# Ten spare rows in each product of layer 0, and one rest product for both halves of a tile

## The chip, the cores and the metric

One core of a Trainium2 chip runs the kernel. The metric is the device time of one execution in microseconds (us). The engines that matter here are TensorE (PE in the profile, PEld for its weight loads), VectorE (DVE), ScalarE (ACT), GpSimd (POOL), and SyncE (SP), which issues most of the DMAs.

## The reference, cut to what matters

A table look-up gives 39 fields of 16 numbers for each of 2048 samples. Two interaction layers and a small dense head follow. The change is in layer 0.

```python
def _cin_layer(h, h0, W, b):
    z = jnp.einsum('bhd,bmd->bhmd', h, h0)         # all products of two fields
    z = z.reshape(z.shape[0], -1, z.shape[-1])
    y = jnp.einsum('oc,bcd->bod', W, z) + b[None, :, None]
    return jax.nn.relu(y)
h0 = x                                             # (2048, 39, 16)
y0 = _cin_layer(h0, h0, W0, b0)                    # layer 0: 39*39 products, 128 outputs
next_hidden, direct0 = (y0[:, :64, :], y0[:, 64:, :])
direct1 = _cin_layer(next_hidden, h0, W1, b1)      # layer 1: 64*39 products, 128 outputs
result = jnp.sum(jnp.concatenate([direct0, direct1], axis=1), axis=-1)
```

In layer 0 both factors are x, so 39*40/2 = 780 different products are enough; the weights of (h, m) and (m, h) are added beforehand.

## The kernel before, in words

**Tiling.** 2048 samples make 16 tiles of 128. The 16 numbers of a field are split in two halves of 8, so a half has 128*8 = 1024 columns, two PSUM banks of 512. For each half of each tile, layer 0 and then layer 1 are computed. The order on PE and DVE is, for tile i of the loop: layer 0 of the odd half of tile i, layer 1 of its even half, layer 0 of the even half of tile i+1, layer 1 of the odd half of tile i.

**Units.** DVE multiplies two tiles of field rows (`form`, L1078), which gives a unit of 1, 2 or 3 products side by side. Units go through a ring of six slots (`unit_ring`, NUNIT = 6). PE multiplies each product of 128 rows and 512 columns with 128 columns of weights and adds into PSUM (`plain`, L635). Half of the units of layer 1 are split in a high and a low part by ACT (`highs1`, L914) and DVE (L1120), and PE makes three short passes with them (`split`, L645). A float32 product of `plain` is two instructions on PE in the profile.

**Layer 0.** Five tiles of x (`x_tiles`, NX = 5) hold the 39 fields shifted, three rows for each field, 117 rows in all. Tiles 0, 1, 2 times tiles 3, 4 make six products (UNITS0), which give 702 of the 780. Seven spare rows (117 to 123) in tiles 0, 3 and 4 give 14 more in two of the six. The 64 that are left come from a rest product (`left_tiles`, LEFT): its partitions 0 to 63 belong to the first bank, 64 to 127 to the second, so that DVE forms it with one instruction of 512 columns (`form_left`, L1062), and PE takes it as two products of 64 rows, one for each bank (`left_part`, L624). This is done in both halves. In a half, DVE makes five instructions for layer 0: four of 3*512 columns and the rest product.

**Waits.** DVE waits for the DMAs of its operands (`arrived`) and for a free slot (`slot_free`): the unit six places earlier has been used. PE waits for the unit, and ahead of each layer for the evacuation of its PSUM tile by ACT (`evacuate0`, `evacuate1`). ACT's `evacuate0` writes `hidden`, which SP's `load_t` spreads to `t_tiles` for layer 1.

**Queues.** SP issues in the order of `tile(i)`: `load_x(i+1, 0)`, `load_t(i, 1)`, `load_s(i, 1)`, `load_x(i+1, 1)`, `load_t(i+1, 0)`, `load_s(i+1, 0)`. A `load_x` makes 12 DMAs: five of x (L450), three of spare rows (L449), four for the rest product (L452). For the first tile, ACT issues the spare rows (L896) and the rest product's DMAs (L900). The second half of the first tile has rooms of its own (`spare_head`, `spare_right`, `spare_lefts`). POOL gathers the table rows, 39 indirect DMAs for a tile; PE transposes them (`next_x`, L575).

## Time and profile before

| | |
|---|---|
| median of 3 runs | 1509.35 us (1508.3 to 1510.29) |
| the profiled execution | 1508.24 us, of which the span of its instructions is 1506.4 us |
| PE busy | 1457.5 us, 97% of the span |
| DVE busy | 1418.0 us, 94% |
| ACT, POOL busy | 551.6 us (37%), 976.5 us (65%) |
| DMA | 266.01 MB, mean 177 GB/s |
| mean granted TensorE clock | 0.991 of full speed |

The share of busy time is a mean over the whole span. Idle time of an engine is given ahead of the group of instructions that it came before, with what ended it. Matmuls overlap, so the mean duration of one is longer than the distance from one start to the next; distances between starts are what add up. The span has a beginning (to about 60 us), 16 tiles, and a dense head at the end (from about 1452 us).

### The profile page before, as it was taken

The page shows a single profiled execution, that of the slowest core. Times are in us where ns is not written, and L with a number is a line of the kernel's source. Part 1 is how long each engine was busy: PE and PEld are TensorE (multiplying, and loading weights), DVE is VectorE, ACT ScalarE, POOL GpSimd, SP SyncE. Part 2 cuts the span into 40 slices and gives each one's busy share as a digit, 9 for nine tenths or more (in the row PEclk, how much of TensorE's full clock was granted, in tenths as well). Part 3 has the DMA queues.
Part 4 walks back from the last instruction along what each step waited for, and adds up shares of the span by engine and source line. Part 5 has one row for each costly group of instructions (what it writes and reads, how often), then busy time and mean ns, then how long its engine had stood idle before and what let it go on. Part 6 is the DMA issues. An engine that isn't in the chain of part 4 may idle for free.

```text
span 1506.4 us, 15762 instructions
## 1 busy us (share of the span) xinstructions
PE 1457.5 (97%) x4750; PEld 820.4 (54%) x4750; DVE 1418.0 (94%) x1027; ACT 551.6 (37%) x462; POOL 976.5 (65%) x624
## 2 busy tenths in 40 slices
PE   5699899999999999999999999999999999999999
PEld 3254455555555555555555555555555555555567
DVE  7297799999999999999999999999999999999973
ACT  2033233434342433333433334334333343434345
POOL 7788888888888885898888888888858600000000
PEclk9899899999999999999999999999999999999999
DMA  3888978887878897777878898787878877675500
GB/s 114 190 203 191 221 161 209 196 194 181 182 192 189 188 209 192 195 190 171 187 183 196 192 204 198 174 196 186 195 179 195 208 191 202 163 192 122 133 1 1
DMA packets 112136, 266.01 MB, mean 177 GB/s; under 512 B 20677, under 2 KB 46741, under 8 KB 112089
## 3 DMA queue, kind: packets, MB, share of 16 engines
q1 hardware_dynamic: 91168, 259.42, 70.0%
q0 software_dynamic: 19840, 5.30, 4.6%
q10 hardware_dynamic: 1098, 0.91, 0.2%
q8 instruction: 17, 0.28, 0.1%
q14 instruction: 13, 0.11, 0.0%
HBM read 190.23 MB, written 8.21 MB: 132 GB/s over the span
## 4 chain that ended last, share of the span: by engine, by line
PE 71%; DVE 17%; issue 6%; DMA 3%; SPq 1%; ACT 1%; DVEq 0%; ACTq 0%
PE ps L635 44%; PE ps L645 22%; DVE unit_ring L1078 10%; DVE low_ring L1120 4%; PE ps L624 2%; DMA s_tiles<-x_rows 1%; DMA x_tiles<-x_rows 1%; DVE s_tiles L1210 1%; PE ps L765 1%; PE ps L766 1%; PE ps L767 1%; DMA t_tiles<-hidden 1%; DVE feat_a L1179 1%; DVE x_tiles L1210 1%; PE ps_x L575 0%
## 5 line engine op out<-in xcount | busy, mean ns | idle before, releaser
L552 POOL DMA_INDIRECT emb<-in_tbl,ids_ring x605 | 967.3, 1599 | 199.7 <-issue 184.1
L635 PE MATMUL ps<-unit_ring,w_sb 128*128 128x512 f32 (+1 forms) x2048 | 932.5, 596 | 8.0 <-DVE unit_ring L1078 5.9
L1078 DVE TENSOR_TENSOR unit_ring<-s_tiles,t_tiles 128x1024 f32<-128x1024 f32 (+1 forms) x512 | 738.6, 1482 | 15.9 <-DMA t_tiles<-hidden 14.1
L635 PEld LDWEIGHTS ps<-unit_ring,w_sb 128*128 128x128 f32 (+1 forms) x2048 | 384.5, 190 | 408.4 <-issue 372.2
L914 ACT ACTIVATE high_ring<-unit_ring 128x1536 fp32r<-128x1536 f32 (+1 forms) x256 | 324.8, 1272 | 504.2 <-DVE unit_ring L1078 467.8
L1120 DVE TENSOR_TENSOR low_ring<-unit_ring,high_ring 128x1536 fp32r<-128x1536 f32 (+1 forms) x256 | 379.4, 1482 | 7.8 <-ACT high_ring L914 7.8
L645 PE MATMUL ps<-high_ring,w_high 128*128 128x512 f32 x640 | 354.5, 554 | 1.9 <-DVE low_ring L1120 1.9
L645 PE MATMUL ps<-low_ring,w_high 128*128 128x512 f32 x640 | 251.8, 393 | 0.0
L645 PE MATMUL ps<-high_ring,w_low 128*128 128x512 f32 x640 | 249.3, 390 | 0.0
L1078 DVE TENSOR_TENSOR unit_ring<-x_tiles 124x1536 f32<-124x1536 f32 x124 | 209.5, 1748 | 17.6 <-DMA x_tiles<-x_rows 17.1
L645 PEld LDWEIGHTS ps<-high_ring,w_high 128*128 128x128 f32 x640 | 120.8, 189 | 80.1 <-issue 54.6
L645 PEld LDWEIGHTS ps<-high_ring,w_low 128*128 128x128 f32 x640 | 121.0, 189 | 77.8 <-issue 60.8
L948 ACT ACTIVATE direct<-ps,small_sb 128x1024 f32<-128x1024 f32 x32 | 66.3, 2073 | 232.7 <-PE ps L645 230.3
L645 PEld LDWEIGHTS ps<-low_ring,w_high 128*128 128x128 f32 x640 | 120.1, 188 | 28.2
L932 ACT ACTIVATE hidden<-ps,small_sb 64x1024 f32<-64x1024 f32 x32 | 35.5, 1108 | 154.0 <-PE ps L624 150.1
L936 ACT ACTIVATE direct<-ps,small_sb 64x1024 f32<-64x1024 f32 x32 | 70.6, 2206 | 2.1 <-DVE direct_sums L1172 1.3
L1179 DVE TENSOR_REDUCE feat_a<-direct 128x2048 f32 (+1 forms) x16 | 36.4, 2276 | 4.9 <-ACT direct L948 4.9
L624 PE MATMUL ps<-unit_ring,w_sb 64*128 64x512 f32 x128 | 36.1, 641 | 0.0
L1247 DVE TENSOR_TENSOR low_ring<-unit_ring,high_ring 128x512 fp32r<-128x512 f32 x16 | 10.8, 690 | 21.4 <-ACT high_ring L1035 21.4
L618 PE MATMUL ps<-w_sb,ident_sb 128*128 128x512 f32 x26 | 13.9, 685 | 16.9 <-DMA x_tiles<-x_rows 14.7
L1062 DVE TENSOR_TENSOR unit_ring<-left_tiles 128x512 f32<-128x512 f32 x31 | 21.1, 682 | 4.9 <-DMA left_tiles<-x_rows 4.0
L624 PEld LDWEIGHTS ps<-unit_ring,w_sb 64*128 64x128 f32 x128 | 9.6, 184 | 24.3 <-issue 23.5
(77 smaller groups left out, 316.1 us busy)
## 6 DMA issues: line engine op xcount, KB each, us to landing
s_tiles<-x_rows SPq DMA_DIRECT2D x160, 512.0 KB, 12.3
x_tiles<-x_rows SPq DMA_DIRECT2D x155, 468.0 KB
t_tiles<-hidden SPq DMA_DIRECT2D x128, 512.0 KB, 13.8
left_tiles<-x_rows SPq DMA_DIRECT2D x120, 128.0 KB, 8.9
emb<-in_tbl,ids_ring POOLq DMA_INDIRECT x605
x_rows<-x_stage SPq DMA_DIRECT2D x15, 256.0 KB, 2.4
x_rows<-x_stage SPq DMA_DIRECT2D x15, 192.0 KB, 2.1
x_tiles<-x_rows SPq DMA_DIRECT2D x90, 28.0 KB
```

Source lines behind the costliest of these rows:

```text
L552: nc.gpsimd.indirect_dma_start(out=emb[i % EMBS][:, f * D:(f + 1) * D], out_offset=None, in_=tables[f], in_offset=bass.IndirectOffsetOnAxi ...
L624: mm = nc.tensor.matmul(acc[:, q * BANK:(q + 1) * BANK], weights[rows], unit_ring[rows, slot, 0, :], start=first, stop=last)
L635: mm = nc.tensor.matmul(acc[:, q * BANK:(q + 1) * BANK], weights[0:rows, order.index(pair), :], unit_ring[0:rows, slot, n * len(banks) + a ...
L645: mm = nc.tensor.matmul(acc[:, q * BANK:(q + 1) * BANK], weights[:, order.index(pair), :], ring[:, at + n, :], start=False, stop=(last and ...
L914: nc.scalar.activation(high_ring[:, at, :], unit_ring[:, (turn.units + formed - 1) % NUNIT, 0:len(unit), :], ACT.Copy).then_inc(highs_form ...
L932: nc.scalar.activation(hidden[0:H1, :], ps_0[h][0:H1, :], ACT.Relu, bias=b0_sb[0:H1]).then_inc(hidden_ready, 1)
L936: nc.scalar.activation(direct0[h * H1:(h + 1) * H1, :].rearrange("p (b d) -> p d b", d=DH), ps_0[h][H1:P, :].rearrange("p (d b) -> p d b", ...
L948: nc.scalar.activation(direct1[:].rearrange("p h c -> p (h c)").rearrange("p (b d) -> p d b", d=D)[:, h * DH:(h + 1) * DH, :], ps_1[:].rea ...
L1078: nc.vector.tensor_tensor(out[:, 0:len(unit) * len(banks), :], operand(left, [a for a, _ in unit]), operand(right, [b for _, b in unit]), ...
L1120: nc.vector.tensor_tensor(low_ring[0:rows, at, :], whole.pop(0), high_ring[0:rows, at, :].bitcast(F32), ALU.subtract).then_inc(lows_formed, 1)
L1179: nc.vector.tensor_reduce(feat_a[:, bass.ds(i * P, P)], direct1[:].rearrange("p h c -> p (h c)").rearrange("p (b d) -> p b d", d=D), AX_X, ...
L1210: nc.vector.tensor_tensor(one_hot[m][:, g, :, :], number.broadcast_to([HOT_ROWS, chunks, P]), counts.unsqueeze(2).broadcast_to([HOT_ROWS, ...
```

## The change

The six products of layer 0 now have ten spare rows each (117 to 126, in steps of two fields), in all five tiles of x, which give 60 more of the 780. The rest, 18, fits into 32 rows. The rest product is cut in four groups of 32 partitions: two halves times two banks. It is loaded and formed once for a tile, with layer 0 of the even half. PE takes it there as four products of 32 rows, into the four banks of both PSUM tiles: as the last addition to `ps_0[0]` and as the first to `ps_0[1]`, where the odd half's layer 0 goes on adding later. Before that PE waits for the evacuation of `ps_0[1]` (a hook one step ahead of the end).

The odd half has no rest product. So that the count of units stays, its last unit of three products is cut: [(0, 4), (1, 4)] and [(2, 4)]. Its five DVE instructions are two of 3*512 columns, two of 2*512 and one of 1*1024.

`load_x` makes 18 DMAs for the even half (five of x, five of 10 spare rows, eight of 32 partitions for the rest product) and 10 for the odd half. The rooms for the second half's rest product and a clearing of spare rows by DVE in the beginning are dropped.

```diff
-SPARE = F - LEFT_ROWS
-SPARE_FROM = {0: LEFT_ROWS, 3: (LEFT_ROWS + LEFT_SHIFTS[0]) % F, 4: (LEFT_ROWS + LEFT_SHIFTS[1]) % F}
+LEFT_PARTS = [(h, q) for h in range(HALVES) for q in range(NBANK)]
+LEFT_ROWS = P // len(LEFT_PARTS)
+SPARE, SPARE_STEP = 10, 2
+SPARE_FROM = {0: 19, 1: 20, 2: 21, 3: 0, 4: 1}
...
-UNITS0 = [[(0, 3), (1, 3), (2, 3)], [(0, 4), (1, 4), (2, 4)], [LEFT]]
+UNITS0 = ([[(0, 3), (1, 3), (2, 3)], [(0, 4), (1, 4), (2, 4)], [LEFT]],
+          [[(0, 3), (1, 3), (2, 3)], [(0, 4), (1, 4)], [(2, 4)]])
...
                 for j in X_ORDER:
-                    if j in SPARE_FROM:
-                        sp.dma_start(head_tiles[P0:ROWS0, j, :], spares[j]).then_inc(x_loaded[j], 16)
                     sp.dma_start(x_tiles[:, j, :], views[j]).then_inc(x_loaded[j], 16)
-                for side, q, view in lefts:
-                    sp.dma_start(left_tiles[q * HALF:(q + 1) * HALF, side, :], view).then_inc(left_loaded, 16)
+                    sp.dma_start(head_tiles[P0:ROWS0, j, :], spares[j]).then_inc(x_loaded[j], 16)
+                for n, side, view in lefts:
+                    sp.dma_start(left_tiles[left_rows(n), side, :], view).then_inc(left_loaded, 16)
...
-            def left_part(acc, slot, first, last):
+            def left_part(slot):
                 weights = w0_sb[:, PLAIN0.index(LEFT), :]
-                for q in range(NBANK):
-                    rows = slice(q * HALF, (q + 1) * HALF)
-                    mm = nc.tensor.matmul(acc[:, q * BANK:(q + 1) * BANK], weights[rows], unit_ring[rows, slot, 0, :],
-                                          start=first, stop=last)
+                for n, (h, q) in enumerate(LEFT_PARTS):
+                    rows = left_rows(n)
+                    mm = nc.tensor.matmul(ps_0[h][:, q * BANK:(q + 1) * BANK], weights[rows], unit_ring[rows, slot, 0, :],
+                                          start=(h == 1), stop=(h == 0))
                 mm.then_inc(plains_used, 1)
...
-            def layer0(i, turn, h):
-                layer(ps_0[h], STEPS0, ROWS0, (w0_sb, None, None), (PLAIN0, None), before(i, turn), turn)
+            def layer0(i, turn, h, evacuated=None):
+                def right_half_free():
+                    if evacuated is not None:
+                        pe.wait_ge(l0_evacuated, evacuated)
+                layer(ps_0[h], STEPS0[h], ROWS0, (w0_sb, None, None), (PLAIN0, None), before(i, turn), turn,
+                      hook=right_half_free if h == 0 else None, hook_at=len(STEPS0[h]) - 2, begun_before=(h == 1))
...
             def layer0_odd(i, turn=L0_ODD):
-                if not (isinstance(i, int) and i == 0):
-                    pe.wait_ge(l0_evacuated, i * HALVES)
                 layer0(i, turn, 1)
...
-            nc.vector.memset(spare_head[P0 // 32 * 32:P, first:last + 1, :], 0.0).then_inc(feat_zeroed, 1)
             nc.vector.memset(feat_b[0:H1, :], 0.0).then_inc(feat_zeroed, 1)
```

## Rows read from the trace of the kernel before

**Rows 1.** The page's first part: span, then busy time of two engines.
```profile
span 1506.4 us, 15762 instructions
PE 1457.5 (97%) x4750; PEld 820.4 (54%) x4750; DVE 1418.0 (94%) x1027; ACT 551.6 (37%) x462; POOL 976.5 (65%) x624
```

**Rows 2.** Busy time by windows: stretch and length, PE, PEld, DVE, ACT, POOL, clock, DMA.
```profile
605.17:690.75 85.58, 85.58 (x263) 47.74 (x262) 85.52 (x62) 32.01 (x25) 80.61 (x14) 1.00 0.77 187
```

**Rows 3.** Timeline of DVE over one tile: start, length, line, operands, count.
```profile
607.20 0.68 DVE L1062 TENSOR_TENSOR unit_ring<-left_tiles 128x512 f32<-128x512 f32 x1
...
630.02 3.48 DVE L1078 TENSOR_TENSOR unit_ring<-s_tiles,t_tiles 128x1024 f32<-128x1024 f32 x3
633.43 1.21 DVE L1120 TENSOR_TENSOR low_ring<-unit_ring,high_ring 128x1024 fp32r<-128x1024 f32 x1
...
637.97 3.47 DVE L1078 TENSOR_TENSOR unit_ring<-s_tiles,t_tiles 128x1024 f32<-128x1024 f32 x3
...
644.77 6.75 DVE L1078 TENSOR_TENSOR unit_ring<-x_tiles 124x1536 f32<-124x1536 f32 x4
651.45 0.68 DVE L1062 TENSOR_TENSOR unit_ring<-left_tiles 128x512 f32<-128x512 f32 x1
652.05 5.08 DVE L1078 TENSOR_TENSOR unit_ring<-s_tiles,t_tiles 128x1536 f32<-128x1536 f32 x3
...
692.81 0.68 DVE L1062 TENSOR_TENSOR unit_ring<-left_tiles 128x512 f32<-128x512 f32 x1
```

**Rows 4.** Timeline of PE and PEld around a rest product, from several narrow windows.
```profile
611.73 4.45 PE L635 MATMUL ps<-unit_ring,w_sb 124*128 124x512 f32 x10
615.59 0.59 PE L635 MATMUL ps<-unit_ring,w_sb 124*128 124x512 f32 x1
616.11 0.19 PEld L624 LDWEIGHTS ps<-unit_ring,w_sb 64*128 64x128 f32 x2 [0.76 <-issue]
616.11 0.30 PEld L624 LDWEIGHTS ps<-unit_ring,w_sb 64*128 64x128 f32 x4 [0.76 <-issue]
616.11 0.70 PE L624 MATMUL ps<-unit_ring,w_sb 64*128 64x512 f32 x2
617.17 2.84 PE L635 MATMUL ps<-unit_ring,w_sb 128*128 128x512 f32 x6
...
621.90 2.73 PE L635 MATMUL ps<-unit_ring,w_sb 128*128 128x512 f32 x6
...
642.03 1.88 PE L635 MATMUL ps<-unit_ring,w_sb 128*128 128x512 f32 x4
```

**Rows 5.** Timeline of PE and DVE, and one window, where tile 2 is transposed.
```profile
162.11 1.30 PE L575 MATMUL ps_x<-ident_sb,emb 128*128 128x128 f32 x5 [7.09 <-issue]
183.01 1.76 DVE L1078 TENSOR_TENSOR unit_ring<-s_tiles,t_tiles 128x1536 f32<-128x1536 f32 x1 [0.82 <-PE ps L635]
162.00:167.30 5.30, 5.19 (x11) 3.06 (x12) 2.05 (x2) 1.71 (x3) 4.18 (x4) 0.50 0.91 249
```

**Rows 6.** Timeline of the first tile's layer 0.
```profile
53.85 6.76 DVE L1078 TENSOR_TENSOR unit_ring<-x_tiles 124x1536 f32<-124x1536 f32 x4 [17.15 <-DMA x_tiles<-x_rows]
64.63 0.69 DVE L1062 TENSOR_TENSOR unit_ring<-left_tiles 128x512 f32<-128x512 f32 x1 [4.01 <-DMA left_tiles<-x_rows]
66.17 1.13 PE L624 MATMUL ps<-unit_ring,w_sb 64*128 64x512 f32 x4
```

**Rows 7.** Timeline of DVE in the last tile.
```profile
1421.94 1.76 DVE L1120 TENSOR_TENSOR low_ring<-unit_ring,high_ring 128x1536 fp32r<-128x1536 f32 x1 [1.52 <-ACT high_ring L914]
```

**Rows 8.** SP's timeline, the chain of waits and DVE's timeline at a later tile.
```profile
1130.48 0.32 SPq L449 DMA_DIRECT2D x_tiles<-x_rows  x1
...
1132.04 2.81 SPq L452 DMA_DIRECT2D left_tiles<-x_rows  x4
1144.32 15.38 DMA s_tiles<-x_rows
1165.79 3.41 DVE L1078 TENSOR_TENSOR unit_ring<-s_tiles,t_tiles 128x1536 f32<-128x1536 f32 x2
```

More of the change, by code:

```diff
@@ L127, in steps_of @@
             for n, unit in enumerate(units) if n not in split_at]
-STEPS0, STEPS1 = steps_of(UNITS0, SPLIT_AT0), steps_of(UNITS1, SPLIT_AT1)
+STEPS0 = [steps_of(units, SPLIT_AT0) for units in UNITS0]
+STEPS1 = steps_of(UNITS1, SPLIT_AT1)
 def parts(unit):
@@ L441, in load_x @@
                 views = [x_view(i, h, j) for j in range(NX)]
-                spares = {j: spare_view(i, h, j) for j in SPARE_FROM}
-                lefts = [(side, q, left_view(i, h, side, q)) for q in reversed(range(NBANK)) for side in range(2)]
+                spares = [spare_view(i, h, j) for j in range(NX)]
+                lefts = [(n, side, left_view(i, part, side, q)) for n, (part, q) in enumerate(LEFT_PARTS)
+                         for side in range(2)] if h == 0 else []
                 sp.wait_ge(units_formed, last_use)
@@ L472, in load_second_x @@
             def load_second_x():
-                for q in range(NBANK):
-                    for side in range(2):
-                        sp.dma_start(spare_lefts[q * HALF:(q + 1) * HALF, side, :], left_view(0, 1, side, q))\
-                            .then_inc(second_left, 16)
                 for j in X_ORDER:
@@ L630, in plain @@
                 if unit == [LEFT]:
-                    left_part(acc, slot, first, last)
+                    left_part(slot)
                     return
@@ L648, in split, with layer @@
                 mm.then_inc(splits_used, 1)
-            def layer(acc, steps, rows, weights, orders, done, turn, split_first=False, hook=None, hook_at=0):
+            def layer(acc, steps, rows, weights, orders, done, turn, split_first=False, hook=None, hook_at=0, begun_before=False):
                 whole, high, low = weights
@@ L664, in plain_part @@
                         plain(acc, part[n], whole, orders[0], (turn.units + formed + n) % NUNIT, rows,
-                              step == 0, last)
+                              step == 0 and not begun_before, last)
                     def split_part(n, last):
@@ L1105, in layer @@
                         if unit == [LEFT]:
-                            form_left((turn.units + formed) % NUNIT, spare_lefts if left is spare else left_tiles)
+                            form_left((turn.units + formed) % NUNIT)
                         else:
@@ L1136, in arrived @@
                     if unit == [LEFT]:
[L1137 to L1140 removed]
+                        dve.wait_ge(left_loaded, (tile + 1) * LEFT_LANDED)
                         return
@@ L1143, in arrived, with layer1 @@
                         if second:
-                            dve.wait_ge(second_x[j], LANDED[j])
+                            dve.wait_ge(second_x[j], LANDED)
                         else:
-                            dve.wait_ge(x_loaded[j], nth * LANDED[j])
+                            dve.wait_ge(x_loaded[j], nth * LANDED)
                         waited.add(j)
                 tiles = spare if second else x_rows0
-                layer(STEPS0, ROWS0, tiles, tiles, before(i, turn), turn, previous, arrived)
-            def layer1(i, turn, h, between=(), previous=STEPS1 + STEPS0, reduce_at=REDUCE_AT):
+                layer(STEPS0[h], ROWS0, tiles, tiles, before(i, turn), turn, previous, arrived)
+            def layer1(i, turn, h, between=(), previous=None, reduce_at=REDUCE_AT):
                 waited = set()
+                if previous is None:
+                    previous = STEPS1 + STEPS0[1 - h]
                 def arrived(unit):
@@ L1198, in _ @@
             spare = spare_head[0:ROWS0]
-            first, last = (f(set(range(NX)) - set(SPARE_FROM)) for f in (min, max))
             nc.vector.memset(ones_sb, 1.0).then_inc(ones_ready, 1)
@@ L1279, in layer0_rows @@
         if (a, b) == LEFT:
-            places += [(r * len(LEFT_SHIFTS) + m, n, r, (r + shift) % F)
-                       for r in range(LEFT_ROWS) for m, shift in enumerate(LEFT_SHIFTS)]
+            places += [(r, n, r, (r // 2 * 2 + LEFT_BASE + r % 2 * LEFT_APART) % F) for r in range(LEFT_ROWS)]
             continue
@@ L1297, in layer0_rows @@
     for laid in (forward, backward):
-        laid[HALF:, PLAIN0.index(LEFT)] = laid[:HALF, PLAIN0.index(LEFT)]
+        for n in range(1, len(LEFT_PARTS)):
+            laid[n * LEFT_ROWS:(n + 1) * LEFT_ROWS, PLAIN0.index(LEFT)] = laid[:LEFT_ROWS, PLAIN0.index(LEFT)]
     assert len(seen) == F * (F + 1) // 2
```

75 lines of the change are left out of this document (34 added, 41 removed).

## The prediction

> **What bounds the kernel now.** I first read the busy times of the page: PE 97%, DVE 94% of the span [rows 1]. That makes two candidates, so the next view is the busy time by windows for one tile, from one tile's transposes to the next's. In 85.58 us PE is busy for 85.58 and DVE for 85.52 [rows 2]. Both are full. This is the main thing to see: a change that shortens one of them alone moves nothing but the idle time of that one.
>
> Are these true capacities, or does one engine merely look full because it is stretched by the other? The DVE timeline answers it. Four forms of 1536 columns start at 644.77 and the next instruction at 651.45, so one takes 1.67 us; three of 1024 take 630.02 to 633.43, 1.137 each; one of 512 takes 651.45 to 652.05, 0.60 [rows 3]. The same distances come back all through the steady part with no gap, so DVE works at its own pace; from one even rest product to the next it needs 692.81 - 607.20 = 85.61 us [rows 3]. PE has no idle time either [rows 2]. They run in step because the ring of six slots lets neither drift far: early on DVE waited for a slot [rows 5], and at the end of the even half's layer 1 PE starts on a unit that was finished 642.03 - 641.44 = 0.59 us before (the third of three forms from 637.97 with 3.47 us) [rows 3, 4]. So PE has 0.6 us of reserve there, and no more. The new period of a tile is the larger of the two engines' new sums.
>
> **The change, part by part.**
>
> PE, one rest product less. An ordinary float32 instruction follows the last after (615.59 - 611.73)/9 = 0.429 us. The rest product's first starts 616.11 - 615.59 = 0.52 after its predecessor, 0.09 more; the next ordinary one starts 617.17 - 616.11 = 1.06 later; and the six behind it take 2.84 instead of 2.73, 0.11 more [rows 4]. Together 1.26 us for one rest product; before there are two in a tile, 2.52.
>
> PE, the new group of four. No row shows 32-row groups. The nearest row is the 64-row pair: two of its instructions start at 616.11 and both are done after 0.70 us, and the next ordinary product starts 1.06 after the first, so the two products run side by side (two ordinary ones would take 4 * 0.429 = 1.72); two weight loads lie within 0.19 us and all four within 0.30, though one alone takes 0.19 or little less [rows 4]. If the four groups run side by side in the same way, x = 1.26 us, since each still passes 512 columns twice. If they ran strictly one after another, it would be 8 * 0.429 = 3.43 and the 0.20 of the edges, 3.63. If they went two by two, 2 * 1.06 + 0.20 = 2.32. A value below 1.26 is excluded by the two passes of 512 columns (0.86) and the edges and drain seen at the pair. I take 1.26, as the pair differs only in the number of groups; its four parts go to four different PSUM banks, as its two go to two. PE's period is then 85.6 - 2.52 + 1.26 = 84.35, or in general 83.1 + x.
>
> The Trainium skill has a measured case of this, which is less than ideal ("TensorE: Matmul & The Clock Gate", Part 3: Packing small matmuls): four products of K=32, N=512 packed by rows ran 3.07 times as fast as unpacked. By that, as an estimate, the group is 3.43/3.07 = 1.12 and 0.20 of edges, 1.32 us. Against the change speaks "TensorEngine Tiling (Array Packing)", Key Properties: to change the tiling mode drains the engine. The extra 0.09 and 0.11 at the pair's edges [rows 4] agree with that, and they are in the 1.26; the sum would be the same by either.
>
> DVE. An even half's layer 0 stays: four of 1.67 and one of 0.60. The odd half's goes from 4 * 1.67 + 0.60 = 7.28 to 2 * 1.67 + 3 * 1.137 = 6.75, 0.53 less [rows 3]. 127 partitions instead of 124 cost nothing: the 128-partition forms of layer 1 take the same 1.67 for 1536 columns (5.08 with the last one's tail for three) [rows 3]. DVE's period is then 85.61 - 0.53 = 85.08 us.
>
> So DVE sets the new period, 85.08, as long as x is under 1.98. PE's remaining gain (0.7 us of each tile) becomes idle time at the end of the even half's layer 1, since the reserve of 0.6 us is gone in the first tile. **The change is bought on PE, but paid out at DVE's rate.**
>
> Where this counts. Until tile 2's transposes PE follows the gathers: it sat idle for 7.09 us before 162.11 [rows 5]. What the beginning gains or loses goes into that gap. Behind it DVE is a full ring ahead and waits for PE's first units of layer 0, the last time at 183.01 [rows 5]; these units don't change. From there DVE runs free to the last tile. Layer 0 of the odd half comes in that stretch for tiles 2 to 15, 14 times: 14 * 0.53 = 7.4 us. Some short waits of DVE for slots go too, as PE frees them sooner; I allow 0.2. In the last tile DVE waits 1.52 us for ACT [rows 7], which must empty PSUM between two layers 1 that follow each other. PE reaches that point at DVE's heels already now, so I keep it.
>
> The beginning. The first tile's layer 0 waits for its rest product's DMAs: DVE 4.01 us, to 64.63; PE takes the unit at 66.17, some 0.9 after it is formed [rows 6]. ACT now issues five spare loads for three and eight rest loads for four (the same bytes in all, 8 * 64 KB), so the last may land 0 to 3 us later; less the 0.9, up to 2 us of delay. The first odd half gives 1.26 back, since PE bounds it. All of that, -1.3 to +2, lies in the gap of 7.09. The clearing that DVE drops was hidden by its wait of 17.15 us for x [rows 6].
>
> SP's queue. The even `load_x` has six DMAs more: two spares at about 0.45 with the gap between issues, and eight short rest loads for four long ones of 0.70 (2.81 for four) [rows 8], if as slow each, 2.8 more, if half as slow, 0. So +0.9 to +3.7 us, and behind it stand `load_t` and `load_s`. The third load of s landed at 1144.32 + 15.38 = 1159.7, and DVE needs it at 1165.79, a cover of 6.1 us [rows 8]. I cost it at nothing. The odd `load_x` has two fewer and 0.4 MB less. The new wait ahead of the group of four (`right_half_free`) has all of PE's later work behind it, but the evacuation that it asks for followed the odd half's layer 0, a whole layer 1 earlier (617.17 to 642.03 and longer) [rows 4]: nothing.
>
> **Sum.** Span 1506.4 - 7.4 - 0.2 = 1498.8. The profiled execution took 1508.24, 1.8 more than its span; the median of the runs is 1509.35, 1.1 above that. Forecast: 1509.35 - 7.6 = **1501.7 us**.
>
> **The rivals.**
>
> A. PE keeps the bound in part (chance 0.10). Weight loads of eight instead of four could queue: 8 * 0.19 = 1.5, the last pass and the edges 0.6, x = 2.1, period 85.2, -0.4 for 14.5 tiles: 1503.5. Two by two, x = 2.32, period 85.4, -0.2 * 14.5: 1506.5. For it: no row shows more than two groups at once. Against it: the pair's loads overlap fully [rows 4].
>
> B. Slower: the four groups run one after another (0.04). x = 3.63, PE's period 86.73, 1.1 more than now; over 14.5 tiles +16: 1525.5. It decides from x = 2.5 upward, where PE's new sum passes 85.6. Against it stands the pair.
>
> C. Slower: s comes late (0.04). If SP's delay and the transfers' together pass the cover of 6.1 us, each further us costs one in each tile; a delay of 8.1 us costs 2 * 14 - 7.6 = +20: 1530. That is over twice what the issue times give.
>
> D. The clock (0.08). After the idle time before 162.11, PE's clock was granted at 0.50 (1.2 GHz) from 162.00 to 167.30 [rows 5]. If a later beginning shortens the idle time so that the clock stays at 2.4 GHz, up to half of 5.3 us is gained: 1499.1. "TensorE: Matmul & The Clock Gate" of the Trainium skill, HAM oscillation, says that idle gaps bring the slow clock back; the row agrees, and it is how D would work.
>
> E. Nothing comes out (0.04): DVE's saving is lost in a wait that I don't see: 1509.
>
> F. PE alone is the bound and the full 1.26 a tile counts, -18: 1491 (0.02). DVE's gapless timeline excludes it, unless its forms stretch with PE's work.
>
> **Chances and range.** My forecast, within 1500 to 1503.2, has 0.68. The gather's landing before 162 shifts everything by a us either way, and the unknown x and the clock add their ends: 1498.5 to 1505.3 leaves out B, C, E, F and half of A, under 2 in 10. A measurement can tell 0.2%, 3 us. Faster by that: forecast, most of A, D, F, 0.85. Within it: the rest of A and E, 0.07. Slower: B and C, 0.08.
>
> **What would show each step.** PE's group of four: 32-row instructions, eight within about 1.1 us, and the next ordinary one 1.06 later. DVE: odd rest products gone, three forms of 1024 columns of x in 3.4 us, period 85.1, no gaps from about 183 us on. PE: a wait for DVE of some 0.7 us in each tile, at the end of the even half's layer 1, and x4750 instructions as before. The last start behind the transposes of tile 2 near 162. It is wrong if PE shows no such wait (the group costs 2 us or more), or if DVE shows waits for DMAs of s or t in the steady part.

## The result, and the profile after

| | before | after | ratio, 95% interval |
|---|---|---|---|
| four runs of each | 1509.82 us | 1498.93 us | 0.9935 [0.9923, 0.9947] |
| the changed kernel again, in the set of the experiments | 1508.92 us | 1500.49 us | 0.9947 [0.9935, 0.996] |
| the profiled execution, first set | 1508.24 us, span 1506.4 | 1498.65 us, span 1496.8 | |

The ratio and its interval are worked out from all runs of a set; they are not the quotient of the two medians, which is 0.9928 in the first row.

The forecast was 1501.7 us, a ratio of 0.9950, with the range 1498.5 to 1505.3. The changed kernel is faster, and the time lies in the range near its low end. Its span is 9.6 us shorter, 2.0 more than the 7.6 forecast. The second profile of the same kernel has a span of 1498.1 us, 8.3 shorter.

The page of the changed kernel: the busy times of its first part, three groups of its fifth part (busy, mean ns, then the idle time ahead), and one row of the DMA issues.

```profile
PE 1444.0 (96%) x4750; PEld 817.0 (55%) x4750; DVE 1408.3 (94%) x1026; ACT 552.6 (37%) x462; POOL 937.3 (63%) x624
...
L634 PE MATMUL ps<-unit_ring,w_sb 128*128 128x512 f32 (+1 forms) x2048 | 928.9, 595 | 15.6 <-DVE unit_ring L1082 13.5
...
L623 PE MATMUL ps<-unit_ring,w_sb 32*128 32x512 f32 x128 | 18.2, 640 | 0.4 <-DVE unit_ring L1064 0.4
...
left_tiles<-x_rows SPq DMA_DIRECT2D x120, 64.0 KB
```

PE has the same 4750 instructions as in [rows 1], as forecast, but is busy for 13.5 us less, and it now waits 13.5 us for units of DVE. 128 of its instructions are the new 32-row ones, eight in each of the 16 tiles.

One tile by windows, from one tile's transposes to the next's, as [rows 2] shows it of before (stretch and length, PE, PEld, DVE, ACT, POOL, clock, DMA), and then the long steady stretch:

```profile
600.05:685.18 85.13, 84.67 (x263) 47.47 (x262) 85.07 (x62) 32.09 (x25) 61.66 (x42) 1.00 0.81 189
190.00:1400.00 1210.00, 1203.88 (x3710) 674.98 (x3709) 1209.13 (x868) 452.59 (x352) 785.75 (x499) 1.00 0.78 185
```

The period is 85.13 us. PE is idle for 0.46 us of it and 6.1 us in 1210, where before it had no idle time at all; DVE is still full. Where PE waits, and how the group of four runs, is in PE's timeline (start, length, line, form, count, idle time ahead in brackets):

```profile
636.31 1.98 PE L634 MATMUL ps<-unit_ring,w_sb 128*128 128x512 f32 x4 [0.46 <-DVE unit_ring L1082]
...
652.49 0.59 PE L634 MATMUL ps<-unit_ring,w_sb 127*128 127x512 f32 x1
653.01 0.31 PEld L623 LDWEIGHTS ps<-unit_ring,w_sb 32*128 32x128 f32 x8 [0.76 <-issue]
653.02 1.14 PE L623 MATMUL ps<-unit_ring,w_sb 32*128 32x512 f32 x8
...
653.55 0.61 PE L623 MATMUL ps<-unit_ring,w_sb 32*128 32x512 f32 x4
654.09 1.12 PE L634 MATMUL ps<-unit_ring,w_sb 128*128 128x512 f32 x2
654.09 2.41 PE L634 MATMUL ps<-unit_ring,w_sb 128*128 128x512 f32 x5
```

The first 32-row instruction starts 0.53 us after its predecessor, the next ordinary one 1.07 after that; the pair of 64 rows has 0.52 and 1.06 in [rows 4]. All eight weight loads lie within 0.31 us, as the four of the pair did within 0.30. So x, which the prediction took as 1.26, is 0.10 + 1.07 + 0.10 = 1.27 (the five instructions from 654.09 on take 2.41 where five ordinary ones take 4 * 0.429 + 0.59 = 2.31). By the Trainium skill ("TensorE: Matmul & The Clock Gate", Part 3: Packing small matmuls), where four packed products ran 3.07 times as fast as unpacked, the middle of the group would take, as an estimate, 3.43/3.07 = 1.12; it took 1.07, a factor of 3.43/1.07 = 3.2, and 2.7 with the edges.

DVE's timeline: the first tile, the last two early waits for a slot, the odd half's layer 0, and the wait in the last tile.

```profile
53.61 6.76 DVE L1082 TENSOR_TENSOR unit_ring<-x_tiles 127x1536 f32<-127x1536 f32 x4 [19.26 <-DMA x_tiles<-x_rows]
65.60 0.69 DVE L1064 TENSOR_TENSOR unit_ring<-left_tiles 128x512 f32<-128x512 f32 x1 [5.22 <-DMA left_tiles<-x_rows]
...
177.69 1.80 DVE L1082 TENSOR_TENSOR unit_ring<-s_tiles,t_tiles 128x1536 f32<-128x1536 f32 x1 [1.11 <-PE ps L634]
180.27 1.76 DVE L1082 TENSOR_TENSOR unit_ring<-s_tiles,t_tiles 128x1536 f32<-128x1536 f32 x1 [0.77 <-PE ps L634]
...
680.95 6.83 DVE L1082 TENSOR_TENSOR unit_ring<-x_tiles 127x1536 f32<-127x1536 f32 x5
687.70 5.12 DVE L1082 TENSOR_TENSOR unit_ring<-s_tiles,t_tiles 128x1536 f32<-128x1536 f32 x3
...
1412.31 1.76 DVE L1124 TENSOR_TENSOR low_ring<-unit_ring,high_ring 128x1536 fp32r<-128x1536 f32 x1 [1.51 <-ACT high_ring L916]
```

The odd half's layer 0 takes 687.70 - 680.95 = 6.75 us, as forecast, against 7.28. The rest product's loads come 1.0 us later than in [rows 6] (65.60, 64.63), and the tail wait is kept (1.51, [rows 7] has 1.52). But the three forms behind layer 0 take 5.12 us on the timeline, and [rows 3] has 5.08 for the same three: a little of DVE's gain is missing there. That turned out to matter.

The difference of the spans splits at the end of DVE's last early wait for a slot, at 183.01 before [rows 5]:

| | span | that wait ends | from there to the end |
|---|---|---|---|
| before | 1506.4 | 183.01 | 1323.4 |
| after | 1496.8 | 180.27 | 1316.5 |
| after, second profile | 1498.1 | 181.57 | 1316.5 |

Of the 9.6 us, 6.9 come from the steady part, the same in both profiles (14 tiles of 85.62 - 85.13 = 0.49). The other 2.7, or 1.4 in the second profile, come from the beginning, for which the forecast had given nothing. The two misses, 0.7 us too much for the steady part and 1.4 to 2.7 too little for the beginning, cancel in part. Two questions follow: what sets 85.13, and what moved the beginning.

### The profile page after: what moved, and what is told of

It reads as the page before. It is cut to its first block, busy times and chain, and to the rows that moved or that the text cites. A ratio compares the mean times of both kernels' runs of the same rounds, so it can differ in the third digit from the quotient of the medians.

```text
span 1496.8 us, 15889 instructions
## 1 busy us (share of the span) xinstructions
PE 1444.0 (96%) x4750; PEld 817.0 (55%) x4750; DVE 1408.3 (94%) x1026; ACT 552.6 (37%) x462; POOL 937.3 (63%) x624
## 4 chain that ended last, share of the span: by engine, by line
DVE 40%; PE 22%; issue 22%; SPq 7%; DMA 7%; ACT 2%; DVEq 1%; ACTq 0%
DVE unit_ring L1082 26%; PE ps L634 12%; DVE low_ring L1124 9%; PE ps L644 6%; DMA s_tiles<-x_rows 4%; SPq L488 2%; DVE feat_a L1182 2%; SPq L499 1%; SPq L452 1%; SPq L455 1%; ACT high_ring L916 1%; DVE direct_sums L1175 1%; DMA x_rows<-x_stage 1%; PE ps L768 1%; DVE s_tiles L1212 1%
## 5 line engine op out<-in xcount | busy, mean ns | idle before, releaser
L550 POOL DMA_INDIRECT emb<-in_tbl,ids_ring x605 | 928.1, 1534 | 194.8 <-issue 184.3
L634 PE MATMUL ps<-unit_ring,w_sb 128*128 128x512 f32 (+1 forms) x2048 | 928.9, 595 | 15.6 <-DVE unit_ring L1082 13.5
L1082 DVE TENSOR_TENSOR unit_ring<-x_tiles 127x1536 f32<-127x1536 f32 (+1 forms) x139 | 210.5, 1576 | 19.3 <-DMA x_tiles<-x_rows 19.3
L563 POOL DMA_DIRECT2D ids_ring<-in_ids x15 | 9.0, 599 | 54.6 <-PE ps_x L573 52.4
L616 PE MATMUL ps<-w_sb,ident_sb 128*128 128x512 f32 x26 | 13.9, 687 | 14.3 <-DMA x_tiles<-x_rows 12.2
L1175 DVE TENSOR_REDUCE direct_sums<-direct 128x128 f32<-128x1024 f32 x16 | 19.3, 1209 | 0.0
L623 PE MATMUL ps<-unit_ring,w_sb 32*128 32x512 f32 x128 | 18.2, 640 | 0.4 <-DVE unit_ring L1064 0.4
```

The source lines that it names most:

```text
L550: nc.gpsimd.indirect_dma_start(out=emb[i % EMBS][:, f * D:(f + 1) * D], out_offset=None, in_=tables[f], in_offset=bass.IndirectOffsetOnAxi ...
L634: mm = nc.tensor.matmul(acc[:, q * BANK:(q + 1) * BANK], weights[0:rows, order.index(pair), :], unit_ring[0:rows, slot, n * len(banks) + a ...
L1082: nc.vector.tensor_tensor(out[:, 0:len(unit) * len(banks), :], operand(left, [a for a, _ in unit]), operand(right, [b for _, b in unit]), ...
L1175: nc.vector.tensor_reduce(direct0_sums[:], direct0[:].rearrange("p (b d) -> p b d", d=DH), AX_X, ALU.add).then_inc(sums0, 1)
```

## The experiments on the steady part

**The changed kernel again**, for the scatter.

> The changed kernel once more, beside the experiments on it. Every theory: 1499, ratio to before 0.9935 (9.8 us less). My working gives 7.6 of that; the 2 us more, if they come back, belong to the stretch ahead of tile 2, where the two profiles differ by 2.7 us at the last of DVE's waits for PE's slots (180.27 for 183.01).

It measured 1500.49, 0.9947 [0.9935, 0.996]: the same steady part to 0.1 us, and a beginning 1.3 us longer. What differs between executions lies ahead of 183 us.

**DVE's saving given back.** One more multiplication of 512 columns in each odd layer 0.

```diff
+                            if unit == [(2, 4)]:
+                                nc.vector.tensor_tensor(slot[:, 2, :], left[:, 0, 0:BANK], left[:, 1, 0:BANK], ALU.mult)
                             form(slot, granule, left, right)
```

> The changed kernel, with the 0.60 us of DVE put back that the rest product took in the odd half: a form of 512 columns into the third, unused bank of the last unit's slot. PE and the DMAs are those of the changed kernel. Theory (DVE sets the period): 14 times 0.60 = 8.4 us more, 1507.3, ratio 0.999. Rival (the gain is PE's 1.26 us a tile, cut by something else): no change, 1499. Rival (the gain comes from 4.6 MB less of transfers): 1499.

It measured 1507.16, 0.999 [0.9981, 0.9998]: the expected 1507.3, and nearly the whole gain is gone, though PE still has its 1.26 us a tile. One tile by windows:

```profile
600.00:685.68 85.68, 84.68 (x262) 47.52 (x262) 85.62 (x63) 32.07 (x25) 75.38 (x11) 1.00 0.71 184
```

PE is idle for 1.00 us of a tile and DVE sets the pace. The period is 85.08 + 0.60 = 85.68, exactly DVE's sum; it rose by 0.55 only, as though 0.05 us of each tile in the changed kernel were not DVE's own work.

**PE's reserve used up in two doses.** One or two more ordinary products (0.86 us each) on the last unit of the odd layer 0; the diff is that of one, the other has `range(2)`.

```diff
+                if unit == [(2, 4)]:
+                    for _ in range(1):
+                        nc.tensor.matmul(acc[:, 0:BANK], weights[0:rows, order.index((2, 4)), :],
+                                         unit_ring[0:rows, slot, 0, :], start=False, stop=False)
                 for n, pair in enumerate(unit):
```

> The changed kernel, with one of its 128-row products repeated in the odd half (two instructions, 0.86 us of PE a tile), so that the output isn't the reference's. Theory: PE has 0.7 to 0.8 us to spare in each tile, so nearly all of it is hidden: 0 to 2 us more, 1499 to 1501. Rival (PE sets the period): 0.86 times 15 = 13 us more, 1512.

> The same with the product repeated twice (1.72 us of PE a tile; the output isn't the reference's). Theory: past the spare 0.75, the rest counts in full: 0.95 times 14.5 = 14 us more, 1513, so the step from one repeat to two is 12 to 13 us where the first cost 0 to 2. Rival (PE sets the period): 26 us more, 1525, both steps alike.

One measured 1502.75, 0.9957 [0.9943, 0.9971], 2.3 above the changed kernel and above the 1501 that I had as its upper end; two 1512.71, 1.0029 [1.0017, 1.0041], 12.2 above it. So the second dose cost 10 us where the first cost 2.3: the curve has a knee, inside the first dose. (I expected 12 to 13 for the second. The steady part gives that, 14 * 0.84; the beginning of the one profiled execution with two is 1.9 us shorter than with one.) With two, a window of 86 us and DVE's timeline show:

```profile
600.00:686.00 86.00, 86.00 (x267) 48.35 (x265) 85.11 (x62) 31.99 (x25) 65.99 (x43) 1.00 0.78 187
```

```profile
352.12 1.76 DVE L1086 TENSOR_TENSOR unit_ring<-s_tiles,t_tiles 128x1536 f32<-128x1536 f32 x1 [0.82 <-PE ps L638]
```

PE is full and DVE waits 0.82 us for a slot in every tile. Most periods are 86.10 (DVE's waits end at 610.43 and 696.52, for example), so PE's own sum in the changed kernel is 86.10 - 1.72 = 84.38, and with one dose 85.24; that kernel's mean period is 85.26. The forecast for PE was 84.35. The knee lies at 85.13 - 84.38 = 0.75 us of added work, so the largest harmless x is 1.27 + 0.75 = 2.02, and the prediction had 1.98.

**Each half of the change alone.** In the kernel before, the odd rest product is made nearly nothing on one engine: PE takes 32 columns of it in one product of 128 rows, or DVE forms 32 columns. The rest of that product is left out, and with PE alone the last ordinary product ends the addition into the second bank.

```diff
             def left_part(acc, slot, first, last):
                 weights = w0_sb[:, PLAIN0.index(LEFT), :]
+                if acc is ps_0[1]:
+                    for q, count in enumerate((32,)):
+                        mm = nc.tensor.matmul(acc[:, q * BANK:q * BANK + count], weights, unit_ring[:, slot, 0, 0:count],
+                                              start=first, stop=last)
+                    mm.then_inc(plains_used, 1)
+                    return
...
```

> The kernel before, with PE's part alone: in the odd half the two 64-row rest products are replaced by one of 32 columns (the rest's share is left out of the odd half, so the output isn't the reference's). PE has some 0.8 to 1.0 us a tile less; DVE forms everything as before. Theory (both engines are full, DVE's own period is 85.61 of 85.62): nothing in the steady part, at most 1 us from the beginning: 1508.5 to 1509.8. Rival (PE bounds the kernel before): 0.9 times 15 = 13 us less, 1496.

```diff
-            def form_left(slot, lefts):
-                nc.vector.tensor_tensor(unit_ring[:, slot, 0, :], lefts[:, 0, :], lefts[:, 1, :],
-                                        ALU.mult).then_inc(units_formed, 1)
+            def form_left(slot, lefts, columns=BANK):
+                nc.vector.tensor_tensor(unit_ring[:, slot, 0, 0:columns], lefts[:, 0, 0:columns],
+                                        lefts[:, 1, 0:columns], ALU.mult).then_inc(units_formed, 1)
...
+                                      32 if odd else BANK)
```

> The kernel before, with DVE's part alone: in the odd half DVE forms 32 columns of the rest product instead of 512 (0.5 us a tile less; what PE takes for the rest is stale, so the output isn't the reference's). PE is as before. Theory: PE's own period of 85.6 stays: 1509 to 1510. Rival (DVE alone bounds the kernel before): 14 times 0.5 = 7 us less, 1502.5.

PE alone: 1508.89, 0.9998 [0.9989, 1.0006]. DVE alone: 1509.76, 1.0003 [0.9994, 1.0013]. One tile of each by windows, PE alone first:

```profile
600.00:685.62 85.62, 84.85 (x261) 47.69 (x260) 85.56 (x62) 32.09 (x25) 77.12 (x11) 1.00 0.77 188
```

```profile
600.00:685.60 85.60, 85.60 (x263) 47.74 (x262) 85.00 (x62) 32.05 (x25) 63.23 (x40) 1.00 0.81 187
```

The period stays at 85.6 in both, and the saving stands in the table as idle time of the engine that got it. This is the prediction's first reading of [rows 2], now shown: both engines were at their limit, and only a change to both moves the period.

**What makes the last 0.05 us.** My forecast for the period was DVE's sum, 85.08; it is 85.13, and in place of short waits that go there is a small one in each tile. DVE's timeline of the changed kernel gives my reading of it. First the form that waits:

```profile
604.23 3.47 DVE L1082 TENSOR_TENSOR unit_ring<-s_tiles,t_tiles 128x1536 f32<-128x1536 f32 x2
605.95 1.76 DVE L1082 TENSOR_TENSOR unit_ring<-s_tiles,t_tiles 128x1536 f32<-128x1536 f32 x1
```

Then the forms behind which PE waits (its row at 636.31 is shown above), and the same form one tile later:

```profile
632.77 3.49 DVE L1082 TENSOR_TENSOR unit_ring<-s_tiles,t_tiles 128x1024 f32<-128x1024 f32 x3
...
691.06 1.76 DVE L1082 TENSOR_TENSOR unit_ring<-s_tiles,t_tiles 128x1536 f32<-128x1536 f32 x1
```

The form at 605.95 starts 1.72 us after the one at 604.23, not 1.67. The profile shows no idle time there, but I read the 0.05 us as a wait for its slot: this one distance is 0.03 to 0.07 us too long in 11 of the 14 tiles, and in none of the kernel with 0.60 us more on DVE. From there DVE works without a gap until the third of three forms is done at 636.26; PE, which waits for it, goes on at 636.31 and works without a gap until it frees the slot for the form at 691.06. That is a loop over both engines, closed by the ring of six slots: 30.3 us on DVE, 54.7 on PE, 85.1 for the round, a little more than either engine's own sum (85.08 and 84.38). Before, the same loop had reserves, of which the 0.59 us in [rows 4] is one.

I came to this reading only after the next run had missed what I expected of it. `join_sums0`, an addition of 64x128 that costs DVE 0.44 us a tile and lies outside DVE's stretch of the loop, moves to POOL. By DVE's sum the period falls to 84.64, and that was my expectation; by the loop nothing happens.

```diff
+            def join_sums0(i, gathers):
+
+                for n in range(EMBS):
+                    pool.wait_ge(gathered[n], 16 * sum(F if t > 0 else POOLED for t in range(gathers) if t % EMBS == n))
+                pool.wait_ge(sums0_moved, i + 1)
+                own = feat_b[H1:P, i * P:(i + 1) * P]
+                nc.gpsimd.tensor_tensor(own, own, direct0_sums[H1:P, :], ALU.add).then_inc(sums0_joined, 1)
+                pool.wait_ge(sums0_joined, i + 1)
...
             for i in range(TILES):
+                if i >= 3:
+                    join_sums0(i - 3, i)
...
-                nc.vector.tensor_tensor(own, own, direct0_sums[H1:P, :], ALU.add).then_inc(sums0_joined, 1)
```

> The changed kernel, with the small addition that joins the sums of direct0 (0.29 us on DVE, 0.44 with the extra distance ahead of it, once a tile) moved from DVE to POOL, which has a third of its time free; the output stays the reference's. Theory (DVE sets the changed kernel's period of 85.13, PE's own sum is 84.36): up to 14 times 0.44 = 6.2 us less than the changed kernel; if the ring's slots take back as much as they did in the change, 4.5 to 6: 1494 to 1495.5, ratio 0.990 to 0.991. Rival (PE sets the period after the change): 1500, ratio 0.9945. Rival (POOL's later gathers or a shared port slow DVE): above 1500.

> The same move in the kernel before; the output stays the reference's. Theory (there PE's own period is 85.6, so that less work on DVE buys nothing): 1508 to 1509.5, ratio 0.999 to 1.000. Rival (DVE sets the period before the change): 6 us less, 1502.5, ratio 0.996.

In the changed kernel: 1500.46, 0.994 [0.9927, 0.9953], the same as without the move and none of the 4.5 to 6 us that I expected, with a mean period of 85.134 as before it. In the kernel before: 1507.66, 0.9991 [0.9982, 1.0], with an unchanged period of 85.62 (PE is the bound there). In the first of the two, DVE's timeline shows where the freed 0.44 us went:

```profile
438.22 1.76 DVE L1095 TENSOR_TENSOR unit_ring<-s_tiles,t_tiles 128x1536 f32<-128x1536 f32 x1 [0.40 <-PE ps L647]
```

In every second tile it became a wait for a slot, at the very form that starts DVE's stretch of the loop (the third behind the odd layer 0, the one at 605.95 above). In the other tiles that wait is 0.13 to 0.15 us, and one form of DVE takes 0.28 us longer, where POOL's addition is under way (below). So the rival, that POOL's addition slows DVE, is real in every second tile; the tiles with the wait of 0.40 us show that the gain is lost without it too.

The opposite test, planned with the loop in mind, takes work out of that stretch: `sum0`, 1.13 us, goes from the even to the odd layer 1, with the join still on POOL and ACT's `move_sums0` behind it.

```diff
-                return (((lambda: sum1(before_last),) if before_last is not None else ()),
-                        (lambda: sum0(last),))
...
+                return ((lambda: sum1(before_last),), ())
...
                 layer0(i, L0_EVEN, i + 1, 0)
+                sum0(i)
                 layer1(i, L1_ODD, 1, joins_of(i))
```

> The changed kernel with the join on POOL, as in after_join_on_pool, and with one DVE instruction moved: the reduction sum0 (1.13 us) goes from the middle of the even half's layer 1 to the start of the odd half's. No engine has less work than in after_join_on_pool (DVE's sum 85.08 - 0.44 = 84.64 us a tile, PE's 84.36). Theory now: what holds 85.13 there is a chain over both engines that the ring of six slots closes once a tile: DVE from the freed slot behind the odd layer 0 to the last plain unit but one of the even layer 1 (30.3 us), then PE from that unit to the odd layer 0's second unit of the next tile (54.7 us). sum0 lies in DVE's leg, the join did not. Without its 1.13 the chain is 84.0, DVE's sum is the longest, and the join's 0.44 is paid out at last: period 84.6 to 84.7, 6 to 7 us less than the changed kernel, 1493 to 1494, ratio 0.990. Rival (POOL's addition or a shared port stretches DVE's work, which would also explain that after_join_on_pool gained nothing): period 85.13, ratio 0.994.

It measured 1814.3, 1.2023 [1.2006, 1.2039], where I expected 1493 to 1494, for a reason of its own (below). But the tiles that this didn't disturb show what was asked. Two successive rest products in DVE's timeline, and the same tile of the kernel with the join alone on POOL:

```profile
222.51 0.68 DVE L1078 TENSOR_TENSOR unit_ring<-left_tiles 128x512 f32<-128x512 f32 x1
...
307.15 0.69 DVE L1078 TENSOR_TENSOR unit_ring<-left_tiles 128x512 f32<-128x512 f32 x1
```

```profile
223.13 0.68 DVE L1077 TENSOR_TENSOR unit_ring<-left_tiles 128x512 f32<-128x512 f32 x1
...
267.96 1.76 DVE L1095 TENSOR_TENSOR unit_ring<-s_tiles,t_tiles 128x1536 f32<-128x1536 f32 x1 [0.41 <-PE ps L647]
...
308.27 0.69 DVE L1077 TENSOR_TENSOR unit_ring<-left_tiles 128x512 f32<-128x512 f32 x1
```

307.15 - 222.51 = 84.64 us, DVE's own sum without the join, against 308.27 - 223.13 = 85.14 with the wait of 0.41 us in it. Every other undisturbed tile has 84.64 as well, though each follows a disturbed one, so that no two in a row were seen. With 1.13 us less in its DVE stretch the loop is no longer the bound, and DVE's sum is. The three results together (85.68 with 0.60 more outside the stretch, 85.13 with 0.44 less outside, 84.64 with 1.13 less inside) fit the loop, and DVE's sum alone doesn't give the second.

## The experiments on the beginning

In the changed kernel tile 2's transposes start at 160.38 and in its second profile at 161.03, at 162.11 before. They wait for gathers, whose last issue on POOL ended at 154.69 and 154.47, against 153.50 before. So the gathers landed earlier though they were issued later: 5.7 and 6.6 us from the last issue to the transposes, not 8.6. The change takes rest loads away just ahead of this point.

**The rest product loaded once a tile**, in the kernel before. Both halves use the even half's data.

```diff
-                lefts = [(side, q, left_view(i, h, side, q)) for q in reversed(range(NBANK)) for side in range(2)]
+                lefts = [(side, q, left_view(i, h, side, q)) for q in reversed(range(NBANK)) for side in range(2)
+                         if h == 0]
...
-                            dve.wait_ge(left_loaded, nth * LEFT_LANDED)
+                            dve.wait_ge(left_loaded, (tile + 1) * LEFT_LANDED)
```

> The kernel before, with the transfers' part alone: the rest product's tiles are loaded once a tile (0.5 MB a tile less; the odd half's rest uses the even half's data, so the output isn't the reference's). Theory: transfers are hidden in the steady part: within 1 us of before, 1509. Rival (the change gains by fewer bytes): 3 to 8 us less, 1502 to 1506.

**Only the four loads of tile 1's odd half left out**, the ones nearest to the gap; that half uses old data.

```diff
-                for side, q, view in lefts:
+                for side, q, view in (() if isinstance(i, int) and (i, h) == (1, 1) else lefts):
...
-                            dve.wait_ge(left_loaded, nth * LEFT_LANDED)
+                            early = isinstance(tile, int) and (tile, h) in ((0, 0), (1, 0))
+                            dve.wait_ge(left_loaded, (nth if early else nth - 1) * LEFT_LANDED)
```

> The kernel before, with the four rest loads left out in one place only, the load of tile 1's odd half, which stands ahead of tile 2's gathers (0.5 MB; that tile's odd rest uses the even half's data, so the output isn't the reference's). With the rest loads left out of all odd halves the ratio was 0.9989. Theory (what fewer bytes give, they give in the beginning, where the last gathers of tile 2 land among x, s and t): the same, ratio 0.9985 to 0.9993. Rival (they give it in the steady part): 1.000. Rival (chance): 1.000.

The first measured 1507.13, 0.9989 [0.998, 0.9998], somewhat more than the 1 us that I allowed, the second 1506.6, 0.9984 [0.9975, 0.9992]. Both keep the steady part (1323.5 and 1323.6 us behind DVE's last early wait, a period of 85.62). The gain is all ahead of it, and four small loads are enough for it: the transposes start at 161.33 and 160.91.

```profile
160.91 0.74 PE L575 MATMUL ps_x<-ident_sb,emb 128*128 128x128 f32 x5 [3.29 <-issue]
```

The two ratios are 1.7 and 2.4 us, about what the changed kernel gains beyond its steady part, but the intervals reach from 0.3 to 3.0 and from 1.2 to 3.8. The kernel before with the join on POOL, whose loads are untouched, had 0.9991 [0.9982, 1.0], so a tenth of a per cent is near what these comparisons can tell apart; the second ratio is the stronger. One profile of a kernel is weak evidence here: the other variants of the kernel before, with all its loads, start these transposes between 162.16 and 163.92, and with 0.60 us more work on DVE they started at 164.04, though its loads are those of the changed kernel.

**The clock.** The rival: after the idle time ahead of the transposes, PE's clock is granted at 0.50 (1.2 GHz in place of 2.4) for some us, and a shorter idle time could change that. In the kernel before, PE gets 14 instructions of no use ahead of tile 2's transposes.

```diff
+                if isinstance(i, int) and i == 2:
+                    for _ in range(7):
+                        nc.tensor.matmul(ps_x[:, 0:BANK], ident_sb[:], w1_sb[:, 0:BANK // OUT, :], start=True, stop=True)
                 pe.wait_ge(gathered[n], count)
```

> The kernel before, with seven filler products on PE (6 us, into the PSUM tile that the transposes overwrite) where it waits for tile 2's gathers, so that it isn't idle for 7 us. Theory: the clock is not lowered from 157 to 167 us, and of the 5.3 us run at half speed 2.6 are gained: 1507. Rival (the granted clock has nothing to do with the idle time, or DVE's lead covers it): 1509.6.

It measured 1508.63, 0.9998 [0.9989, 1.0007], not the 1507 that I expected. Its PE timeline, and the windows with the clock in the last column but two:

```profile
155.01 6.17 PE L736 MATMUL ps_x<-w_sb,ident_sb 128*128 128x512 f32 x14
163.32 0.93 PE L575 MATMUL ps_x<-ident_sb,emb 128*128 128x128 f32 x4 [2.14 <-DMA emb<-in_tbl,ids_ring]
```

```profile
155.00:161.20 6.20, 6.18 (x15) 2.47 (x13) 6.14 (x7) 0.00 (x0) 5.28 (x5) 1.00 0.91 182
161.20:163.30 2.10, 0.00 (x0) 0.01 (x1) 0.02 (x1) 0.00 (x0) 1.78 (x2) 1.00 0.89 208
163.50:166.90 3.40, 3.40 (x10) 1.85 (x8) 0.59 (x1) 1.71 (x3) 2.69 (x3) 0.50 0.78 197
```

Even with PE busy up to 2.1 us ahead of the transposes, the half-speed stretch came; it only began later, and PE worked for 3.4 us at half speed against 5.3 in [rows 5]. The same shorter stretch stands in the changed kernel's first profile, and a longer one in its second:

```profile
160.38:163.50 3.12, 3.12 (x8) 2.08 (x9) 0.00 (x0) 1.71 (x3) 2.31 (x3) 0.50 0.30 89
```

```profile
161.03:165.50 4.47, 4.47 (x10) 2.43 (x10) 1.33 (x2) 1.71 (x3) 3.56 (x4) 0.50 0.38 97
```

Half of the slow time is lost: 5.3/2 = 2.6 us before, 1.6 and 2.2 after. From the transposes to the end of DVE's last early wait it is 20.90 us before, 19.89 and 20.54 after: the clock explains 1.0 of the 2.7 us of the first profile and 0.4 of the 1.4 of the second. The rest, 1.7 and 1.0, is the earlier start. In the two kernels with fewer loads the same stretch is 20.50 and 20.03 us, so of what their profiles gain 0.4 and 0.9 us come from the clock and 0.8 and 1.2 from the earlier start; with the filler it is 20.01, but the transposes started 1.2 us later.

## Why the prediction was right, and where it missed

**Both engines full, so both must gain.** Right, and shown by the two halves alone (0.9998 and 1.0003) and by the added work on either side.

**The group of four, x = 1.26.** Right: 1.27 measured, the whole group side by side. Rivals A and B are out: PE's sum is 84.38, where A had PE's period at 85.2 or 85.4 and B at 86.73. E, at 1509, and F, at 1491, are out by the time itself.

**DVE, 0.53 us a tile.** Right as a price: 6.75 us for the odd layer 0. (The rest products at 607.20 and 692.81 in [rows 3] are those of odd halves and not of even ones, as the prediction calls them; the distance is one period all the same.) As a period it was too simple. The step that failed is "Some short waits of DVE for slots go too, as PE frees them sooner; I allow 0.2". Instead the two engines' loop through the ring costs 0.05 us in each tile: 0.49 is paid out, not 0.53, and 6.9 us, not 7.6. The size is small, but the reasoning "the larger of the two sums" has a third member that I hadn't looked for: where the two sums are within 1 us of each other, the loop can be longer than both.

**PE's wait of some 0.7 us a tile at the end of the even layer 1.** Right in its place, 636.31. The profile shows 0.46, as the group ahead of it ends later by its modelled end; by the sums it is 85.13 - 84.38 = 0.75.

**The beginning.** This is the term of the sum that was missed. "What the beginning gains or loses goes into that gap" is true of PE's work, and of the rest loads' delay in the first tile too (1.0 us, inside the forecast's 2, and swallowed by the gap, which is 6.42 us here and 7.30 in the second profile). But the gap's own end is the landing of gathers, and it moved by 1.1 to 1.7 us. I had it in the range as "a us either way" and not in the sum, though the change removes four loads just there, and I had counted those loads. The two experiments without them put 1.7 and 2.4 us on the whole of the beginning, with the wide intervals above. The forecast stayed in its range by that allowance and because the steady part paid 0.7 us less than forecast, which is in part luck. That the gathers land sooner because fewer bytes are in the queues ahead of them was only argued: no run here separates bytes from the count of transfers, or from the time on SP's queue.

**Rival D, the clock.** Its mechanism is real, in part: 0.4 to 1.0 us of the difference between single profiles, out of at most 2.6. The half-speed stretch didn't go away as D asked for, and the filler's median shows no gain from it.

**SP's queue.** The eight rest loads of a tile take 5.42 us to issue, the slow end of my two (2.8 more than 2.81 would be 5.6), and SP's timeline shows `load_t` and `load_s` right behind them:

```profile
1039.98 5.42 SPq L455 DMA_DIRECT2D left_tiles<-x_rows  x8
1045.56 6.06 SPq L499 DMA_DIRECT2D t_tiles<-hidden  x4
1051.90 13.72 SPq L488 DMA_DIRECT2D s_tiles<-x_rows  x5
```

DVE has no wait for a DMA between 190 and 1400 us in either profile, so the cover of 6.1 us held, and rival C is out.

## What to carry to other kernels

When two engines are both full, cost every edit on both, and check by adding work to each: the pair of slopes shows who sets the pace and how much reserve the other has. If they hand work over through a ring, add up the loop from a freed slot through one engine's work, the hand-over and the other's work back to the same slot; it can be the bound while both engines have room in their own sums. And a gap that absorbs work doesn't absorb a change to what ends it: ask of each removed transfer what else was in flight.

## What the runs showed of the hardware

**POOL is held up beside a DVE without gaps.** The 64x128 addition takes 0.45 us on POOL when DVE pauses. In the changed kernel with the join on POOL, the timelines of POOL and (last row) DVE show two kinds of it:

```profile
423.90 14.24 POOL L561 TENSOR_TENSOR feat_b<-feat_b,direct_sums 64x128 f32<-64x128 f32 x1 [6.70 <-issue]
...
512.79 2.07 POOL L561 TENSOR_TENSOR feat_b<-feat_b,direct_sums 64x128 f32<-64x128 f32 x1 [1.36 <-DMA emb<-in_tbl,ids_ring]
```

```profile
512.79 3.69 DVE L1095 TENSOR_TENSOR unit_ring<-x_tiles 127x1536 f32<-127x1536 f32 x2
```

The first ends at 438.14, inside DVE's 0.40 us wait ahead of 438.22, after it had lain beside eleven DVE instructions in a row. The same comes in every second tile: one at 594.38 with 14.01 us ends at 608.39, inside the next such wait, ahead of 608.49. In the tiles between, the addition is done after some 2.0 us (once 0.46) with DVE at work, and DVE's two forms take 3.69 us where two such forms take 3.43 (1.67 + 1.76). So POOL may get its turn beside a busy DVE, which then loses nearly 0.3 us, or may wait for ten or more DVE instructions; what decides between the two is open. The Trainium skill says that DVE and GpSimd share a port pair under an exclusive lock, and that a DVE instruction with two SBUF inputs contends with a GpSimd instruction that reads SBUF ("SBUF — State Buffer", Who interferes with whom). The trace agrees with that contention: 14.24 us in place of 0.45 on POOL, and 3.69 in place of 3.43 on DVE.

In the kernel with `sum0` moved as well, an addition takes 31 to 43 us in every second tile, and two gathers behind it are held up:

```profile
474.49 33.84 POOL L561 TENSOR_TENSOR feat_b<-feat_b,direct_sums 64x128 f32<-64x128 f32 x1 [6.06 <-issue]
...
510.81 21.12 POOL L550 DMA_INDIRECT emb<-in_tbl,ids_ring  x1 [0.30 <-issue]
532.23 42.88 POOL L550 DMA_INDIRECT emb<-in_tbl,ids_ring  x1 [0.30 <-issue]
```

The gathers behind these take 0.94 us each. That is the 1814 us: POOL fell behind, and PE waited for the table rows in every second tile.

```profile
621.46 1.30 PE L586 MATMUL ps_x<-ident_sb,emb 128*128 128x128 f32 x5 [51.74 <-DMA emb<-in_tbl,ids_ring]
```

The kernel before, whose DVE has no pause either, already has such gathers, but only in one tile, where POOL had the time for them:

```profile
638.04 34.93 POOL L552 DMA_INDIRECT emb<-in_tbl,ids_ring  x1 [0.31 <-issue]
```

Over all kernels here it goes by DVE's waits. Five more have a DVE without a wait for a slot in its steady tiles (the one with 0.60 us more on DVE, PE alone, both with fewer loads, and the filler), and each has two or four gathers of over 20 us. The changed kernel, with its 0.05 us, and the five others whose DVE waits for a slot in its steady tiles (both doses on PE, DVE alone, and both with just the join on POOL) have none of over 5.3 us. That DVE's waits are what lets the gathers through is my reading of this pattern; no run changes them alone. By it the steady 0.05 and 0.40 us waits of DVE are not all loss. A version of the changed kernel that takes `sum0` out of the loop, with the join left on DVE, wasn't tried, nor was a ring of more than six slots. None of the kernels here beats the changed one; the one with the join on POOL is equal to it.

**A half-speed stretch after 2.1 us of idle time**, with PE busy for the 6.2 us before at the full clock, is the other. With the filler, which doesn't reach up to the waiting instruction, PE worked at half speed for 3.4 us against 5.3. In the kernel with two more products, whose PE idled only 0.53 us ahead of the transposes, the trace has no such stretch there.
